# Two tiles in each iteration of the expert stage's loop, on four engines

**Profiler page.** How to read it: one execution, slowest core, us unless ns; L and a number is a source line. 1 busy time by engine, 2 the same in 40 slices (tenths; PEclk the granted TensorE clock), 3 DMA queues, 4 the chain that set the end, 5 groups by cost and what they waited for, 6 DMA issues and landing times. The chain is left out here.

```text
span 19433.9 us, 547856 instructions
## 1 busy us (share of the span) xinstructions
PE 16330.1 (84%) x137424; PEld 8981.1 (46%) x137424; DVE 17842.7 (92%) x94498; ACT 14303.1 (74%) x35671; POOL 9643.0 (50%) x18053
## 2 busy tenths in 40 slices
PE   7888788888888888888888888888888888888888
PEld 6777444444444444444444444444444444444444
DVE  3444899999999999999999999999999999999998
ACT  2222677787777778778777777777777777777777
POOL 0000355555555555555555555555555555555555
PEclk8888888888888888888888888888888888888888
DMA  1000000000000000000000000000000000000000
GB/s 41 23 25 25 8 5 5 5 5 5 5 5 5 5 5 5 5 5 5 5 5 5 5 5 5 5 5 5 5 5 5 5 5 5 5 5 5 5 5 4
DMA packets 520432, 145.90 MB, mean 8 GB/s; under 512 B 439995, under 2 KB 507926, under 8 KB 516694
## 3 DMA queue, kind: packets, MB, share of 16 engines
q1 hardware_dynamic: 516886, 106.31, 2.9%
HBM read 76.98 MB, written 29.20 MB: 5 GB/s over the span
## 5 line engine op out<-in xcount | busy, mean ns | idle before, releaser
L912 ACT ACTIVATE space<-bank,hrow 128x384 f32<-128x384 f32 x12672 | 7112.0, 582 | 389.0 <-PE bank L624 306.9
L1353 DVE FIND_INDEX8 idx<-vals,left 128x8 uint16<-128x192 f32 x17424 | 5915.0, 352 | 0.0
L1350 DVE MAX8 vals<-left 128x8 f32<-128x192 f32 x17424 | 5311.6, 346 | 0.0
L624 PE MATMUL bank<-ab,spread 128*128 128x192 f16 x25344 | 4584.5, 271 | 857.9 <-ACT space L912 776.0
L1357 DVE MATCH_REPLACE8 left<-vals,left 128x192 f32<-128x192 f32 x15840 | 5304.7, 342 | 0.0
L1091 POOL TENSOR_TENSOR space<-space,mask 128x384 f32<-128x384 f32 x3168 | 2891.1, 913 | 2518.4 <-ACT space L918 2518.3
L624 PEld LDWEIGHTS bank<-ab,spread 128*128 128x128 f16 x25344 | 1984.9, 102 | 4282.2 <-ACT space L912 1821.5
L635 PE MATMUL zbank<-space,xbd 128*32 128x192 f32 x50688 | 3790.9, 375 | 0.5 <-ACT space L912 0.3
L908 ACT ACTIVATE mask<-bank,hrow 128x384 bf16<-128x384 f32 x3168 | 1848.8, 584 | 1906.1 <-PE bank L619 1903.8
L619 PE MATMUL bank<-low,spread_l 128*128 128x192 f16 x12672 | 1822.2, 274 | 1478.6 <-ACT low L899 1152.6
L619 PEld LDWEIGHTS bank<-low,spread_l 128*128 128x128 f16 x12672 | 1108.4, 105 | 2330.8 <-ACT space L912 1659.3
(11 more groups left out here) (166 smaller groups left out, 23196.5 us busy)
## 6 DMA issues: line engine op xcount, KB each, us to landing
space<-in_x SPq DMA_DIRECT2D x64, 594.0 KB, 4.1
xbd<-xn_scratch SPq DMA_DIRECT2D x1584, 6.0 KB, 1.7
h_scratch<-hout SPq DMA_DIRECT2D x64, 148.5 KB
ht<-h_scratch SPq DMA_DIRECT2D x99, 96.0 KB, 1.9
xn_scratch<-xn SPq DMA_DIRECT2D x99, 96.0 KB, 1.6
hres<-h_scratch SPq DMA_DIRECT2D x99, 96.0 KB, 1.9
out<-ot SPq DMA_DIRECT2D x99, 96.0 KB, 1.6
edn<-in_ed_w SPq DMA_DIRECT2D x2, 1152.0 KB
```

The source lines that it names most:

```text
L624: ins = mm(banks[1 + n % 2][:, i * D:(i + 1) * D], spread[:, g % HALFG, :], ab[:, par, g // HALFG, :, :].rearrange("p e k -> p (e k)"), st ...
L912: af(onehot[:, j, :], src, ACT.Relu, bias=hrow[:, 0:1]).then_inc(s_oh, 1)
L1350: ve.max(v[e], src[e]).then_inc(dch, 1)
L1353: ins = ve.max_index(idx[:, par, e, 8 * r:8 * r + 8], v[e], src[e])
```

**Timings so far.**

| | before |
|---|---|
| time, median of 3 runs | 19424.55 us (19423.96 to 19429.6) |
| the profiled execution | 19436.06 us, span 19433.9 us |
| TensorE (PE) busy | 16330.1 us, 84% |
| VectorE (DVE) busy | 17842.7 us, 92% |
| ScalarE (ACT) busy | 14303.1 us, 74% |
| GpSimd (POOL) busy | 9643.0 us, 50% |
| MAX8 in the sorts | 17424, 346 ns each |
| FIND_INDEX8 | 17424, 352 ns each |
| MATCH_REPLACE8 | 15840, 342 ns each |

**Reference program.**

```python
y = _moe_mlp(hidden_states, sg_w, su_w, sd_w)
for i in range(E):                                   # E = 16, K = 96, D = 192
    gate_feature = hidden_states * pe[i] @ gate_w + gate_b
    gate_weight, gate_idx = jax.lax.top_k(gate_feature, K)
    gate_weight = jax.nn.softmax(gate_weight, axis=-1)
    gathered = jnp.take_along_axis(hidden_states, gate_idx, axis=-1)
    y = y + _moe_mlp(gathered * gate_weight, eg_w[i], eu_w[i], ed_w[i])
yn = (y - mu) * jax.lax.rsqrt(var + 1e-06) * ln_g + ln_b
return jax.nn.silu(yn @ m1_w + m1_b) @ m2_w + m2_b
```

**Change tried.** On each of the four compute engines the loop runs 48 times over two tiles, m * 2 + 1 and m * 2 + 2, and the tiles 97 and 98 stand outside it, behind. No operation, wait, buffer or order within an engine changes; SyncE's loop stays.

```diff
 TILES = TOKENS // 128
+TWOS = (TILES - 2) // 2
 PAIRS = E // 2
...
             tile(0)
-            with pe.Fori(1, TILES - 1) as t:
+            with pe.Fori(0, TWOS) as m:
+                tile(m * 2 + 1)
+                tile(m * 2 + 2)
+            for t in range(1 + 2 * TWOS, TILES):
                 tile(t)
-            tile(TILES - 1)
...
             tile(0)
-            with dve.Fori(1, TILES - 1) as t:
+            with dve.Fori(0, TWOS) as m:
+                tile(m * 2 + 1)
+                tile(m * 2 + 2)
+            for t in range(1 + 2 * TWOS, TILES):
                 tile(t)
-            tile(TILES - 1)
```

**Predicted.** VectorE was taken to set the pace in the expert stage. 49 jumps at 2.73 us give 134 us, less 2 us for start and end: 19424.6 - 132 = 19293 us, 8 times in 10 between 19275 and 19325 us.

**Outcome.** Faster: a run takes 0.63% less time than it did.

The kernel took 19319.56 us (median of 6, 19292.15 to 19333.45) against 19430.17 us before (median of 6): ratio 0.9937, interval 0.9926 to 0.9948, or 110.6 us less. Measured once more beside another set of runs of before, the same kernel took 19302.09 us (median of 4, 19289.65 to 19312.71) against 19437.31 us: ratio 0.9933, interval 0.9916 to 0.9950, or 135.2 us less. Both medians lie in the predicted range, in its upper half; the first gain is 21 us under the forecast one of 132 us, the second 3 us over it.

The account below looks back on a forecast made before the run.

Parts of the forecast that it names:

- VectorE's sorts set the pace: Expert stage: VectorE busy 180.3 and 180.1 of 183 us in two stretches, with no idle time inside a sort.
- TensorE's busy time in two stretches of 183 us: Expert stage: PE (TensorE) busy only 146 to 153 us per stretch, against VectorE's 180.3 and 180.1 us.
- 49 jumps back fewer on VectorE: VectorE's tile loop: 47 jumps back instead of 96, each gap 2.73 us, so 134 us saved.
- the price of the jump: Before a sort's first MAX8: idle gap of 2.73 us per jump back, paid on VectorE's own path.
- a changed start and end: Start and end, where a fifth copy of the tile is fetched: 2 us taken off the gain.
- No time comes back as a wait: VectorE's waits on other engines: none of the 134 us should return, as PE and ACT lose as many gaps.
- 30 us of slack in each tile: PE and ACT in each tile: 30 us of slack, so the saved time should not return as waits.
- a longer body that costs at each sort: Register steps for semaphore counts: 0.2 us before each of 784 VectorE sorts, 157 us added, 19450 us; slower given 0.02.

**Why the prediction was right.**

**What bounds the stage: right.** The prediction said that VectorE's sorts set the pace. With two tiles in an iteration on VectorE alone the kernel took 19335.7 us against 19436.0 us before; with two tiles on the three other engines alone it took 19433.6 us, although TensorE's gaps at the jumps fell from 326.0 to 157.1 us. The prediction put TensorE's busy time in two stretches of 183 us at 146 to 153 us; it was 150.4 and 153.5 us, which changes nothing in the conclusion.

**The main cause: 49 jumps back fewer on VectorE.** VectorE stood idle once at each jump back of the tile loop, 96 times, 262.3 us in all; after the change it does so 47 times, 134.4 us. The sorts themselves did not change (MAX8 346 ns before and 347 ns after, FIND_INDEX8 352 ns both times). With four tiles in an iteration 23 gaps were left and the kernel took 19243.5 us, 192.5 us less than before.

**Why a jump costs that.** The prediction only read the gap as the price of the jump. The runs show what the price is: a wait until the instructions at the far target are there. An added loop of three iterations with nothing in them but a semaphore increment, in each tile, 198 taken jumps in all to a target a few instructions back, made the kernel 67.8 us slower, 0.68 us a tile, and the instruction queue moved 2260 packets against 2259. Taking 49 jumps of the tile loop from VectorE alone took 98 packets and 0.81 MB from that queue. In the trace the next instruction starts 0.20 us after a near branch starts. At the 96 far branches of the kernel before it starts 2.86 us after, and each time a packet of 8192 bytes starts on the instruction queue 0.98 to 1.37 us after the branch. The Trainium skill, "Runtime: NRT & Kernel Launch", section "Instruction fetch mechanics", says that a taken branch to a target outside the two pages at hand, of 16 KiB each, waits until the target's page has been fetched by DMA. The traces agree, with a packet inside each of the 96 stalls, 16.5 KB less on the queue for each far jump taken away, and nothing more for the near ones. What the two packets of each far jump hold is not shown.

**The sum: right in size, with small terms off that happen to cancel.** 49 x 2.73 us = 134 us was forecast for the jumps, less 2 us for a changed start and end, 132 us in all; no run shows those 2 us. A jump costs 2.81 us, since the first MAX8 of a sort otherwise starts 0.08 us before the recorded end of the operation ahead of it; that makes 138 us. On the other side, the gap at the jumps that are left is 2.86 us instead of 2.73 us, 47 x 0.13 = 6 us. Together 132 us. The medians were 110.6 us and, in a second comparison, 135.2 us below before. In the two traces the time from the first sort's start to the last one's fell from 17296.7 to 17160.6 us, 136.1 us. A further 6.5 us of their difference stand before the first sort (it starts at 2061.6 us before and 2055.1 us after), in a stage that the change does not touch.

**No time comes back as a wait: true here, but not for the reason given.** The prediction held that the other engines lose as many gaps and have 30 us of slack in each tile. In the changed kernel VectorE's waits for GpSimd's two reciprocal roots stayed as they were (y's root 13.2 us, 11.0 us before; both together 16.8 us each time). Where VectorE alone lost its jumps the wait for y's root was 44.8 us, and the gain was 100.3 us; with four tiles in each iteration it was 25.4 us. The slack, taken from busy times, says nothing on when one small operation that VectorE waits for is done. So by the waits the change on the other engines was of use: not for their own time, but to keep them in step with VectorE at the tiles without a jump. The times alone do not show it, as the intervals of the ratio overlap (0.9930 to 0.9963 with VectorE alone, 0.9926 to 0.9948 with all four).

**The forecast's risk, a longer body that costs at each sort, came only at the jumps.** The risk was 0.2 us more before each of 784 sorts (the two-tile bodies hold 96 x 8 = 768) for counts worked out from m * 2 + 1. After the change 744 sorts start 0.27 us after the start of the last FIND_INDEX8 of the one before, 0.34 us at most; before the change it was 0.27 us too. Only behind a jump do the register steps lie open: from the first instruction of the body to its first MAX8 they take 0.50 us instead of 0.41 us, one register step more. That is 0.09 of the 0.13 us by which the gap at a jump grew, about 4 us in all.

**What stays open.** The single executions of the changed kernel lie between 19290 and 19333 us, and the two that left a trace are the shortest. In another trace of the changed kernel y's normalisation waited 11.3 us; moved a round later it waited not at all in its trace, and the median stayed where it was (19302.2 against 19302.1 us, each of four executions over 23 to 24 us). That speaks against this wait as the reason of the spread, but does not rule out a few us. The two traced executions show the highest granted clock of TensorE, 0.882 and 0.883 against 0.877 to 0.881 in the others; whether this is a cause of the shorter time or goes with it was not tried.

**What to carry to other kernels.**

Where one engine is busy 98% of a stage and its few idle stretches fall once per iteration with no releaser that fits, count them: if there are as many as jumps back, each body doubled halves them, and the gain is the number of jumps that go times the gap on that engine alone (49 x 2.8 us here; 0.6 to 0.7% of the kernel was measured). Unroll the engines that it exchanges small results with as well, or their own stalls may turn into its waits, as 44.8 us of them did here with VectorE alone. A short loop that jumps back over a few instructions did not pay this price: 0.68 us of the kernel's time for a whole loop of three iterations.

**What was not expected of the hardware.**

The packets of the instruction queues fall with the far jumps: 98 fewer for 49 jumps less on VectorE, and one packet of difference for 198 near jumps. It is not always two for each: with 49 jumps less on each of the three other engines, the queue that VectorE shares lost 150 packets, and the second queue, which did not change with VectorE, lost 99. The idle time at a far jump differs by engine: TensorE's first front matmul behind it waits 3.4 us (326.0 / 96), VectorE's first MAX8 2.7 us. The time from a far branch to the next instruction on VectorE is not quite fixed: 2.76 to 3.15 us in the kernel before, 2.75 to 3.23 us after, for a reason that was not tried.
